# Row scores of four images on the two row halves of the array, in a fused attention kernel with re-laid instruction orders

## The edit

The row scores of images 0 and 1 take the form of images 2 and 3: each `score_rows` stage multiplies two tiles of 128 rows, one on each row half of the array, with the same 512 columns, and the two results lie in the two 512-column halves of one PSUM tile. Images 0 and 1 keep their two alternating tiles. `row_max` yields, as for images 2 and 3, two partial maxima per instruction into `nmp`, and `split_max` merges them with two small operations more where images 0 and 1 had one copy. The same number of score products and reductions is done, on the same number of elements.

The stage lists of TensorE, VectorE, ScalarE, GpSimd and the DMA queue are written anew: the same stages, as many `warm_up`, `keep_warm` and `fill_values` among them, in another order. The loads start with image 0's attention rows, then the parameters, then images 1, 2, 0 and 3. Image 0's group norm of all channels, the zeroing of padded borders and `relu_normed` move to later places on VectorE and ScalarE. Orders of the later images change in many small places, of which one stretch of TensorE's list is shown.

```diff
@@ -488,19 +488,19 @@
                 for n in range(2):
                     sp.dma_start(ob[P:C, n * HB:(n + 1) * HB], xs[c][rows(n), 2, :]).then_inc(s_out[c], 16)
 
+            load_x0_rows()
             load_params1()
-            load_x0_rows()
+            load_params2()
+            load_x(1)
+            load_x(2)
             load_x(0)
-            load_x(3)
-            load_x(2)
-            load_x(1)
-            load_params2()
             load_blocks()
             load_biases()
+            load_x(3)
             shift_t(0)
             shift_u(0)
+            shift_t(1)
             store(0)
...
@@ -668,16 +668,10 @@
                 if j >= behind:
                     pe.wait_ge(*nm_s(b, j + 1 - behind))
                 o = slice((j // 2) * P, (j // 2 + 1) * P)
-                if b < 2:
-                    p = packed(j % 2)
-                    for n in range(2):
-                        last = mm(score_ps[b][j % 2][:, n * HB:(n + 1) * HB], s.qs[p, o], s.ks[p, n * HB:(n + 1) * HB],
-                                  start=True, stop=True)
-                else:
-                    for g in range(2):
-                        p = packed(g)
-                        last = mm(psA[:, g * HB:(g + 1) * HB], s.qs[p, o], s.ks[p, (j % 2) * HB:(j % 2 + 1) * HB],
-                                  start=True, stop=True)
+                for g in range(2):
+                    p = packed(g)
+                    last = mm(score_ps[b][j % 2][:, g * HB:(g + 1) * HB], s.qs[p, o], s.ks[p, (j % 2) * HB:(j % 2 + 1) * HB],
+                              start=True, stop=True)
                 last.then_inc(mx_s.of(b), 1)
 
             def max_rows(b):
@@ -1027,60 +1021,60 @@
             warm_up(2)
             warm_up(3)
             warm_up(4)
-            first_means()
             warm_up(5)
             warm_up(6)
+            setup_ln()
+            first_means()
+            keep_warm()
+            keep_warm()
+            keep_warm()
             keep_warm()
             keep_warm()
             keep_warm()
             center(0)
-            setup_ln()
-            group_means(0, 0)
+            setup_qkv()
             pixel_var(0)
             keep_warm()
             keep_warm()
-            setup_qkv()
             keep_warm()
-            keep_warm()
+            setup_bias()
             rstd_rows(0)
-            setup_bias()
             keep_warm()
             keep_warm()
             keep_warm()
             q_product(0)
             k_product(0)
+            group_means(0, 0)
+            v_product(0)
+            group_means(0, 1)
             keep_warm()
             keep_warm()
             keep_warm()
-            group_means(0, 1)
-            v_product(0)
             score_rows(0, 0)
             keep_warm()
             keep_warm()
-            keep_warm()
-            keep_warm()
             score_rows(0, 1)
+            fill_values(0)
+            fill_values(0)
             score_rows(0, 2)
+            score_rows(0, 3)
             center(1)
-            score_rows(0, 3)
+            score_rows(0, 4)
             pixel_var(1)
-            score_rows(0, 4)
             score_rows(0, 5)
-            fill_values(0)
             setup2()
             score_rows(0, 6)
             score_rows(0, 7)
+            setup2_proj()
             rstd_rows(1)
-            fill_values(0)
-            setup2_proj()
             max_rows(0)
             q_product(1)
             k_product(1)
-            v_product(1)
             scores_t(0, 0)
             fill_values(0)
             fill_values(0)
             fill_values(0)
+            v_product(1)
             score_rows(1, 0)
             score_rows(1, 1)
             scores_t(0, 1)
...
             pv(1, 5)
             group_means(1, 0)
             scores_t(1, 7)
-            group_means(0, 2)
             pv(1, 6)
             pv(1, 7)
             conv1_a(0)
+            conv1_b(0)
+            group_means(0, 2)
             denominators(1)
-            conv1_b(0)
+            conv1_last(0)
             denominator_rows(1)
-            conv1_last(0)
-            proj1_a(1)
-            proj1_b(1)
             transpose_x(0, 0)
             transpose_x(0, 1)
+            proj1_a(1)
+            proj1_last(1)
+            proj1_b(1)
             transpose_x(0, 2)
-            proj1_last(1)
             center(2)
+            pixel_var(2)
             gram_x(0)
-            pixel_var(2)
             gram_w(0)
+            rstd_rows(2)
             group_means(1, 1)
-            rstd_rows(2)
             head_scores(0)
             norms(0)
             q_product(2)
             k_product(2)
+            sp_in_a(0)
+            k_scaled(0)
             v_product(2)
-            k_scaled(0)
-            sp_in_a(0)
             score_rows(2, 0)
...
@@ -1607,21 +1601,14 @@
             def row_max(b, j):
                 s = one[SLOT1[b]]
                 dve.wait_ge(*mx_s(b, j + 1))
-                if b < 2:
-                    t = j // 2 + 4 * (j % 2)
-                    v.tensor_reduce(s.nm[:, t:t + 1], score_ps[b][j % 2][:], AX_X, ALU.max, negate=True).then_inc(nm_s.of(b), 1)
-                else:
-                    v.tensor_reduce(s.nmp[:, j % 2, j // 2:NKT:4], psA[:].rearrange("p (g n) -> p g n", g=2), AX_X, ALU.max,
-                                    negate=True).then_inc(nm_s.of(b), 1)
+                v.tensor_reduce(s.nmp[:, j % 2, j // 2:NKT:4], score_ps[b][j % 2][:].rearrange("p (g n) -> p g n", g=2), AX_X, ALU.max,
+                                negate=True).then_inc(nm_s.of(b), 1)
 
             def split_max(b):
                 s = one[SLOT1[b]]
                 dve.wait_ge(*nm_s(b, NKT))
-                if b < 2:
-                    v.tensor_copy(s.nmr[:, :, 0], s.nm[:]).then_inc(nm_s.of(b), 2)
-                else:
-                    v.tensor_tensor(s.nmr[:, :, 0], s.nmp[:, 0, :], s.nmp[:, 1, :], ALU.min).then_inc(nm_s.of(b), 1)
-                    v.tensor_tensor(s.nm[:], s.nmp[:, 0, :], s.nmp[:, 1, :], ALU.min).then_inc(nm_s.of(b), 1)
+                v.tensor_tensor(s.nmr[:, :, 0], s.nmp[:, 0, :], s.nmp[:, 1, :], ALU.min).then_inc(nm_s.of(b), 1)
+                v.tensor_tensor(s.nm[:], s.nmp[:, 0, :], s.nmp[:, 1, :], ALU.min).then_inc(nm_s.of(b), 1)
                 dve.wait_ge(*nm_s(b, NKT + 2))
                 v.tensor_tensor(s.nmr[:, :, 1], s.nm[:], s.nmr[:, :, 0].bitcast(F32), ALU.subtract).then_inc(nm_s.of(b), 1)
 
@@ -1794,45 +1781,44 @@
                                        ALU.add, ALU.add).then_inc(oo_s.of(c), 1)
 
             setup_zeros()
-            setup_ln()
+            setup_slot1()
             first_stats(0)
             first_stats(1)
+            setup_ln()
             first_moments()
-            channel_stats(0, 0, 0)
+            group_matrices()
             first_group()
-            group_matrices()
+            setup_qkv()
             first_shift()
             normed1_half()
+            channel_stats(0, 1, 0)
+            setup2_a()
+            setup_marks()
+            channel_stats(0, 1, 1)
+            channel_stats(0, 0, 0)
+            pixel_var(0)
+            setup_weights()
             channel_stats(0, 0, 1)
             channel_stats(0, 0, 2)
+            channel_stats(0, 1, 2)
+            setup_bias()
+            moments(0, 1)
+            layer_norm(0)
             moments(0, 0)
-            setup_qkv()
-            pixel_var(0)
-            setup_marks()
+            setup2_b()
             group_stats(0, 0)
-            setup_weights()
-            channel_stats(0, 1, 0)
-            setup2_a()
-            layer_norm(0)
-            setup_bias()
-            channel_stats(0, 1, 1)
-            channel_stats(0, 1, 2)
-            moments(0, 1)
             q_low(0)
             k_low(0)
+            v_copy(0)
             group_stats(0, 1)
-            v_copy(0)
-            group_shift(0, 0)
+            row_max(0, 0)
             group_shift(0, 1)
-            setup_slot1()
-            row_max(0, 0)
             row_max(0, 1)
             row_max(0, 2)
             row_max(0, 3)
             pixel_var(1)
             row_max(0, 4)
             row_max(0, 5)
-            setup2_b()
             setup2_c()
             row_max(0, 6)
             row_max(0, 7)
@@ -1840,7 +1826,8 @@
             layer_norm(1)
             setup2_d()
             channel_stats(0, 2, 0)
-            channel_stats(0, 2, 1)
+            group_shift(0, 0)
+            setup2_e()
             q_low(1)
             k_low(1)
             v_copy(1)
...
@@ -2369,31 +2356,20 @@
 
             load_small()
             setup_ln()
+            zero_front(0)
             zero_back(0, 0)
+            zero_front(1)
             zero_back(0, 1)
-            zero_front(0)
-            zero_back(0, 2)
-            zero_front(1)
-            zero_front(2)
-            zero_front(3)
-            zero_back(0, 3)
-            zero_front(4)
-            zero_front(5)
-            zero_back(0, 4)
```

(241 more changed lines are left out.)

82 lines of the change are left out of this document (31 added, 51 removed).

## What the kernel has to compute

```python
x = x + block1(group_norm(x))
x = x + block2(group_norm(x))

# block1: attention over pixels, on the first 48 channels
xn  = layer_norm_over_channels(x_attn) * ln_w + ln_b
qkv = batch_norm(einsum('oc,bchw->bohw', w_qkv, xn))      # 16 of q, 16 of k, 48 of v
attn = softmax(einsum('bcn,bcm->bnm', q, k) * scale, axis=-1)   # 1024 x 1024 for each image
out = einsum('bcn,bmn->bcm', v, attn)
y   = batch_norm(w_proj @ relu(concat([out, x_skip])))
# block2: attention over channels (8 heads), a 1x1 and a 3x3 convolution of v (conv1, conv2),
# a channel branch (3x3, then a dilated 7x7), a spatial branch (3x3, gelu), and a projection
out = (attended + conv_x) @ proj_w.T + proj_b
```

## Baseline

| what | value |
|---|---|
| time, median of 3 runs | 333.09 us (330.95 to 991.56) |
| profiled execution, its own time | 334.25 us |
| its span, first to last instruction | 332.0 us |
| mean granted TensorE clock | 0.966 |
| TensorE matmuls busy | 309.7 us (93%) |
| VectorE busy | 264.3 us (80%) |
| ScalarE busy | 166.1 us (50%) |
| GpSimd busy | 23.6 us (7%) |
| chain that ended last | PE 63%, DVE 19%, ACT 9%, DMA 4% |

### One profiled run, no edit

The page is one execution under the profiler, slowest core; times in us unless marked ns, Lnnn a source line. Parts: engine busy times, 40 slices in busy tenths (PEclk is TensorE's granted clock), DMA queues, the critical chain, the costliest instruction groups (busy, mean ns, idle before and its releaser), DMA issues.

```text
span 332.0 us, 6558 instructions
## 1 busy us (share of the span) xinstructions
PE 309.7 (93%) x2736; PEld 154.9 (47%) x2736; DVE 264.3 (80%) x506; ACT 166.1 (50%) x290; POOL 23.6 (7%) x30
## 2 busy tenths in 40 slices
PE   7899999999997889999999999999997899999994
PEld 5565663343444544644463446553343264535331
DVE  6769678716588997998879699989868999978654
ACT  4235254754650449576554385375616783474320
POOL 3220100000001300002001200002000001000000
PEclk9789589999998999999999999999999999999998
DMA  7940000000000001300000313000002120013006
GB/s 203 270 154 17 2 0 0 3 0 2 1 2 0 2 0 36 76 2 0 2 3 0 97 35 76 2 0 2 0 35 63 36 62 14 2 37 76 0 0 190
DMA packets 6090, 12.45 MB, mean 37 GB/s; under 512 B 2094, under 2 KB 2734, under 8 KB 5934
## 3 DMA queue, kind: packets, MB, share of 16 engines
q1 hardware_dynamic: 5548, 11.97, 14.0%
q10 hardware_dynamic: 514, 0.08, 0.2%
HBM read 5.32 MB, written 3.15 MB: 26 GB/s over the span
## 4 chain that ended last, share of the span: by engine, by line
PE 63%; DVE 19%; ACT 9%; DMA 4%; issue 2%; POOL 1%; SPq 1%; ACTq 0%; DVEq 0%
PE psB L525 8%; DVE cx L1754 7%; PE psO L710 6%; PE psR L525 4%; PE psR L904 4%; PE psA L525 3%; PE psA L701 3%; DMA up<-up 3%; PE psS L525 2%; PE psA L904 2%; PE psO L525 2%; DVE nm L1612 2%; ACT up L2330 2%; PE psB L1023 2%; PE psS L710 1%
## 5 line engine op out<-in xcount | busy, mean ns | idle before, releaser
L1765 DVE SCALAR_TENSOR_TENSOR dd<-spp,wt,dd 112x1024 f32<-112x1024 f32 x32 | 41.1, 1283 | 1.7 <-ACT dd L2351 1.0
L1754 DVE SCALAR_TENSOR_TENSOR cx<-cpA,dw2w,cx 128x1024 f32<-128x1024 f32 x32 | 40.9, 1277 | 0.3 <-ACT cx L2270 0.2
L2238 ACT ACTIVATE pT<-psA 128x1024 f32<-128x1024 f32 x24 | 24.6, 1023 | 18.7 <-PE psA L701 18.6
L710 PE MATMUL psO<-pT,vt 128*64 128x512 f32 x96 | 24.8, 605 | 0.0
L1754 DVE SCALAR_TENSOR_TENSOR cx<-cpB,dw2w,cx 128x512 f32<-128x512 f32 x32 | 23.8, 745 | 1.2 <-ACT cx L2270 1.1
L1614 DVE TENSOR_REDUCE nmp<-psA 128x2 f32<-128x1024 f32 x16 | 19.6, 1224 | 3.0 <-PE psA L679 3.0
L904 PE MATMUL psR<-up,wb 128*32 128x256 f32 (+1 forms) x336 | 19.9, 381 | 0.6 <-DMA up<-up 0.5
L1515 DVE BATCH_NORM_STATS2 st<-x 128x6 f32<-128x512 f32 x24 | 15.7, 683 | 0.3 <-DMA x<-x_dram 0.2
L904 PEld LDWEIGHTS psR<-up,wb 128*32 128x32 f32 (+1 forms) x336 | 10.0, 109 | 9.3 <-DMA up<-up 1.6
L2598 POOL TENSOR_TENSOR rn<-nrm,mhalf 96x4 f32<-96x4 f32 x4 | 6.5, 1624 | 105.0 <-DVE nrm L1670 105.0
L2598 POOL TENSOR_TENSOR gr<-gvar,mhalf 128x2 f32<-128x2 f32 x8 | 6.4, 800 | 104.7 <-DVE gvar L1557 104.7
(11 more groups left out here) (466 smaller groups left out, 697.8 us busy)
## 6 DMA issues: line engine op xcount, KB each, us to landing
up<-up SPq DMA_DIRECT2D x12, 200.0 KB, 3.1
out_dram<-x SPq DMA_DIRECT2D x8, 256.0 KB, 2.1
x<-x_dram SPq DMA_DIRECT2D x3, 512.0 KB, 8.2
wt<-params_dram SPq DMA_DIRECT2D x1, 1151.5 KB, 11.8
tp<-tp SPq DMA_DIRECT2D x8, 136.0 KB, 2.4
x<-x_dram SPq DMA_DIRECT2D x8, 128.0 KB, 6.9
out_dram<-x SPq DMA_DIRECT2D x8, 128.0 KB, 2.3
x<-x_dram SPq DMA_DIRECT2D x1, 320.0 KB, 4.8
```

What stands on the lines that cost most here:

```text
L710: last = mm(s.o_ps[rows(n), :], s.vt[:, t, :], s.pT[t % 2][:, n * HB:(n + 1) * HB], start=(t == 0), stop=(t == NKT - 1))
L1754: v.scalar_tensor_tensor(acc, img, dw2w[:, blk, tap:tap + 1], acc, ALU.mult, ALU.add).then_inc(cv_s.of(c), 1)
L1765: v.scalar_tensor_tensor(acc, t.spp[:, dy:dy + HH, dx:dx + WW], par("w_spdw")[:, tap:tap + 1], acc, ALU.mult, ALU.add).then_inc(dv_s.of(c), 1)
L2238: a(s.pT[t % 2][:], s.scoreT_ps[:], ACT.Exp).then_inc(ex_s.of(b), 1)
```

## Expected

The prediction took TensorE and VectorE alternating in the row-maximum loop to bound the front, and TensorE work the rest. It summed -2.9 + 0.3 - 1.0 - 0.7, about -4.3 us, from 333.09 to 328.8 us, range 323.5 to 333.5.

## Measured

Slower: a run takes 1.4% more time than it did.

| | before | after |
|---|---|---|
| time, median of 16 runs | 333.61 us (328.52 to 991.56) | 335.87 us (334.12 to 338.91) |
| profiled execution, its own time | 334.25 us | 334.50 us |
| its span | 332.0 us | 332.3 us |
| mean granted TensorE clock in it | 0.966 | 0.985 |

The ratio of after to before is 1.0145, with a 95% interval of 1.0097 to 1.0194. It is larger than the quotient of the two medians (335.87 / 333.61 = 1.007), because runs over 1.5% above their kernel's fastest are left out of it and the kernel before is the one that has them. Both measures say slower; the prediction was 328.8 us.

The account below looks back on a forecast made before the run.

Parts of the forecast that it names:

- The score form: Row-maximum loop of images 0 and 1: cheaper pairs of score products end waits sooner, saving 2.9 us before 0.3 us for merging.
- the price of a pair: Score products of images 0 and 1: two on two row halves run side by side, about 0.5 us instead of 0.73.
- how many counted: Of 16 pairs of images 0 and 1, 6 save 0.23 us each and 3 save 0.5 us; the others hide under VectorE's reductions.
- the merge: Merging the partial row maxima adds one small operation per image, about 0.3 us in all.
- The new orders: Rewritten stage and load orders can give back two things: 1 us by the clock, 0.7 us by earlier operands of image 2.
- the clock: TensorE's granted clock, mean 0.83 over 20 us, costs up to 3.4 us if all on the path; 1 us credited.
- earlier operands of image 2: From 100 to 120 us, where TensorE is busy only 15.90 us and VectorE 18.23 us: 0.7 us credited.
- The way to the other side: First 60 us: shorter score products leave TensorE gaps, the clock drops, image 0's later full loads eat the gain: 334.5 us.
- the rest of the span: Beyond the front, bound by TensorE work that the change leaves as it is, so the front's gain is mostly kept.

## Looking back

### Why the prediction was wrong

**The main cause.** The rewritten lists make VectorE wait for the last of four small loads (a 3.0 KB block of batch-norm parameters) ahead of image 0's pixel variance, though image 0's first steps need nothing of what it then copies. The rewritten order of loads makes that load land at 17.4 us, where it had landed by 12.8 us; about 3 us of this come from a 1,151.5 KB block of parameters that is now issued ahead of three images, and the rest was not tracked down. TensorE then idles for 6.2 us, and the first row scores start at 33.21 us instead of 26.42 us. With only the copy that does this waiting moved behind image 0's layer norm (and its reciprocal roots on GpSimd moved with it) the changed kernel took 332.10 us instead of 335.87 us, 3.8 us less by medians and 3.1 us by means; with the statistics of image 0's full load moved behind the layer norm as well it took 331.25 us.

**The score form: right in the price of a pair, not shown in how many counted.** The prediction took a pair of products on two row halves for about 0.5 us instead of 0.73 us, counted 9 of 16 pairs of images 0 and 1 as ending a wait, and expected 2.9 us less 0.3 us for the merge. A pair takes 0.50 us in the trace after. Put alone into the kernel before, the form took 329.76 us against 333.60 us, a gain of 3.8 us; taken out of the changed kernel it took 338.57 us against 335.87 us, a gain of 2.7 us. The nearness of these to the 2.6 us expected is in part luck. Against executions with the same mean clock to 0.001 the form alone gained 0.2 to 1.8 us, and VectorE had waited for row scores only 4 times in the kernel before, 1.5 us in all, and once, 0.2 us, with the form alone. The Trainium skill, page "TensorE: Matmul & The Clock Gate", section "Part 3: Packing small matmuls — row/col tiling", says that products on different parts of the array can run concurrently; the trace agrees, with two products of 0.49 us each done in 0.50 us together. The merge has one operation more per image, of 0.16 us, as foreseen.

**The new orders: the step that failed.** The prediction counted only what they might give back: 1.0 us for the clock and 0.7 us for earlier operands of image 2. It asked what each move freed and not what each move now waited for: the new waits stood at nothing in its sum. The lists and loads together cost 5.0 us (338.57 us against 333.60 us, with the old score form in both). Taking the wait away gives back 3.8 us of it, and the rest is not assigned. Both halves of the cause could be seen in the diff: a list entry that waits on a semaphore of loads, placed in front of the first image, and a load of 1.15 MB drawn ahead of others. With either half undone the wait is gone or shorter. With the copy moved ahead in the kernel before, whose loads kept their order, the small loads had landed by 12.8 us and the time was 333.37 us, no difference. With the large load put behind the images in the changed kernel, the wait ended at 14.29 us instead of 17.38 us.

**The clock: a dip moved, and the higher mean hid part of the loss.** The prediction expected the clock's mean of 0.83 in the stretch from 20 to 40 us to recover. It fell to 0.78 there, since the idle time now lies ahead of it: the granted clock was 0.50 from 20 to 24 us. The mean over the whole execution did rise, from 0.966 to 0.985. From the first row scores to image 2's first row maximum it was 0.93 before and 1.00 after, and that part took 84.64 us instead of 91.73 us; so in the two profiled executions the clock gave back much of the late front, more than the 1.0 us credited. Against the kernel before with the score form alone, which ran that part at 1.00 too, the changed kernel is only 1.4 us shorter there. At a like clock the loss is plain: three executions of the kernel before at 0.969 took 333.58 to 333.66 us, and three of the changed kernel at 0.969 took 337.07 to 338.91 us, 3.4 to 5.3 us more. Whether the new lists bring the higher clock, or the executions met it by chance, is open.

**The stretch of image 2: shorter, but not by the lists.** From the first multiply-add of conv2 behind block 1's output to image 2's first row maximum, the kernel before took 25.9 us (92.27 to 118.15) and the changed one 24.5 us (93.36 to 117.85). The kernel before with the score form alone took 24.4 us (85.40 to 109.83) with every list as it was. What differs from the kernel before is the clock, which had a mean of 0.91 from 100 to 120 us and 1.00 in the other two; with the copy moved ahead in the kernel before, at 0.91 again, it was 25.9 us, and with the new lists and the old score form, at 1.00, it was 24.5 us. So the credit of 0.7 us for the new lists was for something that the old ones do as well.

**The way to the other side: half right.** The prediction's slower case had TensorE standing idle in the first 60 us, a lower clock behind it and image 0's full load as a drag, at 334.5 us, near the 335.87 us measured. But it named the row maxima as what TensorE would wait for, and saw the clock fall from that. With the form alone TensorE's idle time ahead of the row scores of images 0 and 1 did grow, from 4.5 to 5.9 us, and the clock stayed at 1.00 in that execution. What TensorE waited for was a small parameter load. Image 0's full load holds VectorE for 1.8 us once the copy is out of the way.

**What stays open.** The prediction held that the rest of the span would stay as it was, and in the profiled executions it did: behind image 2's first row maximum the changed kernel took 214.45 us of its profiled span, the kernel before 213.85 us. The four other profiled kernels that have the new lists took 215.84 to 216.01 us there and had a stretch of lower clock that the changed kernel's own profile and the three with the old lists lack. With image 0's rows put ahead of the wait, TensorE's busy time and clock in that stretch were:

```profile
250.00:255.00 5.00, 3.24 (x57) 0.91 0.00 0
255.00:260.00 5.00, 5.00 (x32) 0.75 0.24 55
```

and in the kernel before with the copy moved ahead they were:

```profile
250.00:255.00 5.00, 3.12 (x68) 1.00 0.00 0
255.00:260.00 5.00, 4.36 (x22) 1.00 0.27 59
```

TensorE is about as busy in the first line of either, and only one loses its clock. Whether the later lists bring this on was not tried. It is worth about 2 us, and may be part of why the changed kernel's median (335.87 us) lies above its profiled execution (334.50 us). A loss beyond the wait is there: with image 0's rows put ahead of the wait, four executions at a mean clock of 0.984 took 331.17 to 331.86 us, and one of the kernel before at 0.983 took 330.15 us, although it lacks the faster score form.

### What to carry to other kernels

When a diff reorders a list, read each moved entry for what it waits on, loads above all, and ask what stands behind it in the same list: an engine works in order, so a wait for a tiny load holds everything after it. Judge the order of loads and the place of the waits together: the early wait cost nothing here while its load came early, and 3 to 4 us once the load was late. A higher mean clock can hide such a loss; compare executions at a like clock, and the times at which the same stage starts.

### What the runs showed of the hardware that was not expected

- A 3.0 KB load, issued on ScalarE's queue by 4.5 us, landed at 17.4 us, and at about 18.8 us in the changed kernel with the old score form, while 1,151.5 KB and the images went out on the other queue. With the large load behind the images it landed at 14.3 us, and with the loads in the old order by 12.8 us. The Trainium skill, page "DMA: Bandwidth & Descriptors", section "Issuing engines are not separate DMA queues", says that loads of all queues run on the same 16 DMA engines and interleave; by that rule a queue of its own gives a small load no free way, and the traces agree.
- One and the same kernel spread over 8.5 us with the clock: the kernel before with the score form alone took 325.78 us at a mean granted clock of 0.997 and 334.32 us at 0.961. That is more than any part of this change is worth, and makes single executions a poor witness here.
- The granted clock was low with TensorE busy as well as behind idle time: 0.57 from 12 to 20 us and 0.50 from 36 to 40 us in the kernel before, with TensorE busy for all but 0.01 us of those 12 us, and 1.00 in the same stretches of the kernel before with the score form alone in its fastest execution.
